# Scores of the 64-wide heads: two heads issued together each second step, with three products in place of four

## The chip, the cores and the metric

The program runs on the 8 cores of one Trainium2 chip, one batch element per core, with no traffic between the cores. The metric is the device time of the slowest core in microseconds (us), the median of several runs.

Each core has a TensorE (PE; its weight loads are listed apart as PEld), a VectorE (DVE), a ScalarE (ACT), a GpSimd (POOL) and a SyncE (SP) that issues the DMAs. Each engine works through its own instructions in order and waits on semaphores.

## What is computed

Seven stages follow each other on an activation x of 256 rows by 512 columns per core: an attention with 16-wide heads (l0), a masked attention with 32-wide heads (l1), an MLP (m1), an attention with 64-wide heads (l2), two masked attentions with 32-wide heads (l3s, l3c) and an MLP (m3). The change is in l2, which in the reference is:

```python
# z1ss = x (256 x 512), u1ss = context (256 x 512), 16 heads of 64, 512 queries, 512 keys
h = W_half @ z1ss[:, half] + Winj_half @ u1ss[:, half]     # two column halves, own weights
q, k, v = split(h)                                         # each 16 x 64 x 512
score = einsum('bndi,bndj->bnij', q + r_w_bias, k) * SCALE
prob = softmax(score)
attn_vec = einsum('bnij,bndj->bndi', prob, v)
x = Wo @ attn_vec + bo + z1ss                              # then normalized over the 256 rows
```

## The kernel before

**Precision.** The products with weights and the scores are done on pairs: each fp32 value is kept as a high and a low part in the type fp32r, whose sum is the value. A weight product is three matmuls (high by high, low by high, high by low; the helper `product`, L419 to L421). The transposes and the product of probabilities and values are plain fp32.

**Stage l2.** A *unit* is the scores of one head for one tile of 128 queries: 128 x 512 values, a whole PSUM bank. There are 64 units. A *chunk* holds q and k of two heads (128 rows) and serves 8 units, so there are 8 chunks. Four units (two heads, two query tiles) make one *mix*, the product with v.

The layout of the stacks is what makes the scores cheap. In `q_stack` a head's 64 high rows stand over its 64 low rows, so that one matmul contracts over 128 rows. In `k_stack` the same 64 rows stand twice, once for the high part (e = 0) and once for the low part (e = 1). A unit is two matmuls of 128 rows by 512 columns (L1426): (q high + q low) by k high, then (q high + q low) by k low. That is all four products.

The first chunk's stacks are made on TensorE by selection matmuls with the 0/1 matrix `spread` (steps ksel, L1327, and qsel, L1333), and copied out of PSUM by ACT and DVE. The ksel matmuls of l2 contract over 64 rows: banks turn0 and turn1 from rows 0 to 63, the bank mix and a score bank from rows 64 to 127. Chunks 1 to 7 go through DRAM: `chunk_parts` to `scratch_q`/`scratch_k` (L739), and from there into the stacks (L716 for q, L721 for k), two DMAs per stack. SP issues these and, in the same queue, the loads of later weights (L651).

**The order.** `PLAN` is a list of steps that every engine walks through. In l2 a step p holds, in this order: score(p); turn(p-3), four 128 x 128 transposes of the probabilities (L1442); mix matmuls of an earlier group (L1477, in steps 0, 1 and 2 of each four; in step 2 twice as many, followed by two transposes of the inverse row sums, L1483); the copies and the bookkeeping of ACT and DVE; soft(p), which is the negated row maximum on DVE (L1115) and exp with its row sum on ACT (L900). In its own order ACT does the copy of turn(p-3) (L910; each fourth is DVE's, L1137), the high part of the mix result (L926, once in four steps), then exp(p). After some steps the projections are inserted: k and q of chunk c + 2 after step 8c + 7 (c up to 5), v after steps 2, 11, 13, 27, 29, 43 and 45 (two after step 2), the output projection after 27, 43 and 59. Each of those is 2.8 us of matmuls. No matmul work is inserted between steps 48 and 59.

**Banks.** Three PSUM banks hold scores (`SCORE_BANKS = 3`) and two hold turns. Before score(u), TensorE waits until exp(u-3) has emptied the bank:

```python
if i >= SCORE_BANKS:
    pe.wait_ge(maxed if st.mask else exped, u - SCORE_BANKS + 1)
bank = ps_score[u % SCORE_BANKS]
```

`unit(i)` says which head and which query tile unit i is. Before, the four units of a mix are (head 0, tile 0), (head 0, tile 1), (head 1, tile 0), (head 1, tile 1).

Of the kernel before, what the change touches and what calls it, by code (L numbers as in the profile page):

```python
# [28 lines left out]
P = 128  # L29
ROWS = 256  # L30
COLS = 512
# [22 lines left out]
TURNED_SLOTS = 12  # L54
# [5 lines left out]
SCORE_BANKS = 3  # L60
# [4 lines left out]
class Attention:  # L65
# [38 lines left out]
    def unit(self, i):  # L104

        m, r = divmod(i, self.mix_units)
        g, part = divmod(m, self.group_mixes)
        n, t = divmod(r, self.tiles_apart)
        n, share = n % (P // self.wide), n // (P // self.wide)
        return g, part * self.mix_tiles + t * self.unit_tiles, n * self.per_tile + share  # L110

# [312 lines left out]
def program(nc, t, out):  # L424
    with ExitStack() as ctx:
# [188 lines left out]
        def stack_count(which, st, c):  # L614

            total = 0
            for kind, s, i in PLAN:
                if kind == which and i % 2 == c % 2 and (kind, s.name, i) not in SPREAD:
                    total += 16 * {16: 8, 32: 4, 64: 2}[s.head_dim]
                    if s is st and i == c:  # L620
                        return total
            raise KeyError((which, st.name, c))
# [17 lines left out]
        with nc.Block() as block:  # L640
            @block.sync
            def _(sp):
# [29 lines left out]
                def stack(kind, st, c):  # L672

                    key = (kind, st.name, c)
                    n, src = CHUNK[key], scratch[key]
                    dst = raw((q_stack if kind == "q" else k_stack)[:, c % 2, :])
                    parts = (0, 0, 1, 1) if kind == "q" else (0, 1, 0, 1)

                    before = UNIT0[st.name] + (c - 1) * st.chunk_units
                    if c < 2 and st is not L0:  # L680
                        before = UNIT0[st.name] - (1 - c) * ATTENTIONS[ATTENTIONS.index(st) - 1].chunk_units
                    if kind == "q" and st is L1:

                        before = UNIT0["l1"]
                    if kind == "q" and st is L0 and c == 1:

                        before = st.chunk_units // 2
                    if before > 0:
                        sp.wait_ge(scored, before)

                    sp.wait_ge(spilled[n % 2], 16 * SPILLS[n])
                    done = stacked[kind, c % 2]
                    if st.head_dim == 16 and kind == "q":

                        stack_padded(src, c, 0, COLS if c == 0 else COLS // 2, done)
                    elif st.head_dim == 16:

                        for e in range(2):
                            for s in range(4):
                                a = 64 * e + 16 * s  # L700
                                sp.dma_start(dst[a:a + 16, :].rearrange("r (j n) -> r j n", j=4),
                                             src[:, parts[s], :].rearrange("(j e r) n -> e r j n", e=2, r=16)[e]
                                             ).then_inc(done, 16)
                    elif st.head_dim == 32:

                        for b in range(2):
                            if b == 1:
                                sp.wait_ge(spilled_second[n % 2], 16 * SECONDS[n])
                            for s in range(4):
                                sp.dma_start(dst[32 * s:32 * s + 32, b * 1024:(b + 1) * 1024].rearrange("r (j n) -> r j n", j=4),  # L710
                                             src[parts[s], b].rearrange("(j r) n -> r j n", r=32)
                                             ).then_inc(done if b == 0 else stacked_second[kind, c % 2], 16)
                    elif kind == "q":

                        for s in range(2):
                            sp.dma_start(dst[64 * s:64 * s + 64, 0:1024].rearrange("r (j n) -> r j n", j=2),  # L716
                                         src[:, s, :].rearrange("(j r) n -> r j n", r=64)).then_inc(done, 16)
                    else:

                        for s in range(2):  # L720
                            sp.dma_start(dst[64 * s:64 * s + 64, :].rearrange("r (j e n) -> r j e n", j=2, e=2),  # L721
                                         src.rearrange("(j r) e n -> r j e n", r=64)).then_inc(done, 16)
# [501 lines left out]
            def _(pe):  # L1224
# [23 lines left out]
                def spread_used(st, which, h):  # L1248

                    if st is L2:  # L1250
                        return [h] if which == "q" else [2 * h, 2 * h + 1]
                    return [h // 2 if st is L0 else h % 4]

                def wait_spread(st):
# [40 lines left out]
                for kind, st, i in PLAN:  # L1295
# [14 lines left out]
                    elif kind in ("ksel", "qsel"):  # L1310
# [13 lines left out]
                        if st is L2 and kind == "k":  # L1324
                            for o in range(4):
                                rows = slice(64 * (o // 2), 64 * (o // 2) + 64)
                                nc.tensor.matmul(banks[o][:, :], spread[rows, high:high + P], chunk2[rows, n % 2, o % 2, :],  # L1327
                                                 start=True, stop=True).then_inc(spread_ready, 1)
                        else:
                            for at, part in parts:  # L1330
                                for o in range(outs):
                                    rows = slice(P // outs * o, P // outs * (o + 1))
                                    ins = nc.tensor.matmul(banks[o][:, :], spread[rows, at:at + P], chunk2[rows, n % 2, part, :],  # L1333
                                                           start=part == 0, stop=part == 1)
                                    if part == 1:
                                        ins.then_inc(spread_ready, 1)
# [42 lines left out]
                    elif kind == "score":  # L1379
# [23 lines left out]
                            pe.wait_ge(stacked_second["q", 1], second_stack_count("q", st, c))  # L1403
                        if i == 2:
                            wait_spread(st)
                        if i >= SCORE_BANKS:

                            pe.wait_ge(maxed if st.mask else exped, u - SCORE_BANKS + 1)
                        bank = ps_score[u % SCORE_BANKS]
                        qs, ks = q_stack[:, c % 2, :], k_stack[:, c % 2, :]  # L1410
                        if st.head_dim == 16:

                            a = (h // 2) * COLS
                            ins = nc.tensor.matmul(bank[:, :], q_stack[:, h % 2, a + tile * P:a + (tile + 1) * P],  # L1414
                                                   ks[:, a:a + COLS], start=True, stop=True)
                        elif st.head_dim == 32:
                            a = ((g % 2) * st.group + h) * ROWS
                            for e in range(st.unit_tiles):
                                b = a + (tile + e) * P
                                ins = nc.tensor.matmul(bank[:, e * ROWS:(e + 1) * ROWS], qs[:, b:b + P], ks[:, a:a + ROWS],  # L1420
                                                       start=True, stop=True)
                        else:
                            b = h * COLS + tile * P
                            for e in range(2):
                                a = (2 * h + e) * COLS
                                ins = nc.tensor.matmul(bank[:, :], qs[:, b:b + P], ks[:, a:a + COLS], start=e == 0, stop=e == 1)  # L1426
                        ins.then_inc(scored, 1)
                    elif kind == "turn":
                        u = UNIT0[st.name] + i
# [14 lines left out]
                    elif kind == "mix":  # L1444
# [22 lines left out]
                        for tl in range(P // st.wide):  # L1467
                            if st is L2:
                                a = (g // 2 % 2) * 1024 + j * 256 + (g % 2) * P + tl * 64
                                slot = (u0 + 2 * tl) % TURNED_SLOTS  # L1470
                                moving = turned[:, slot:slot + 2, j * P:(j + 1) * P]
                                dst = bank[0].rearrange("p (s n) -> p s n", s=2)[tl * st.wide:(tl + 1) * st.wide]
                            else:
                                a = j * 512 + (g * st.group + tl * st.per_tile + part) * st.wide
                                moving = turned[:, (u0 + tl) % TURNED_SLOTS, j * st.mix_cols:(j + 1) * st.mix_cols]
                                dst = bank[0][tl * st.wide:(tl + 1) * st.wide]
                            ins = nc.tensor.matmul(dst, v_sb[:, a:a + st.wide], moving, start=(part == 0 and j == 0),  # L1477
                                                   stop=(part == st.per_tile - 1 and j == st.key_tiles - 1))
# [178 lines left out]
```

## Time and profile before

| | |
|---|---|
| median of 3 runs | 621.94 us (620.35 to 667.29) |
| the profiled execution | 617.73 us |
| its span on the slowest core (core 4) | 615.9 us; the other cores 608.3 to 614.5 us |
| mean granted TensorE clock, core 4 | 0.967 |
| busy shares of core 4 | PE 89%, PEld 71%, DVE 61%, ACT 52%, POOL 51% |
| stage l2 on core 4 | first score at 240.7 us, last at 406.2 us |

The spans run from the first to the last instruction of a core. The profiled execution's own time is that of its slowest core's span with 1.8 us around it. The chain of work that ended last names PE for 58% of the span, DVE for 13%, POOL for 11%.

### The profile page before, as it was taken

What the parts mean: (1) busy time and instruction counts of PE and PEld (TensorE: products, weight loads), DVE (VectorE), ACT (ScalarE), POOL (GpSimd) and SP (SyncE); (2) the same over time, 40 slices, a digit from 0 to 9 for tenths busy, and PEclk for the clock granted to TensorE, in tenths of its full rate; (3) what the DMA queues carried; (4) which work ended last, traced back from release to release, by engine and by line L of the source; (5) the groups of instructions that cost most, each with busy time, mean ns of one, the idle gap of its engine ahead of it and who ended that gap; (6) DMA issues with size and microseconds to landing.
All of it is one profiled execution on the core that took longest, in us unless ns stands there. A gap on an engine that the chain in (4) does not pass through costs nothing.

```text
span 615.9 us, 11634 instructions; the slowest of 8 cores (608.3 to 615.9 us)
## 1 busy us (share of the span) xinstructions
PE 548.2 (89%) x4102; PEld 436.1 (71%) x4102; DVE 374.7 (61%) x830; ACT 317.6 (52%) x799; POOL 314.3 (51%) x399
## 2 busy tenths in 40 slices
PE   3899999958889989999999999887998698778997
PEld 2666667945678779877787787555885497457975
DVE  5778785667564455555655555554569668956532
ACT  2599996486342224545535535541367636853321
POOL 5642000901359999796366355022204994114995
PEclk9999999998899999999999999899798799969999
DMA  7280400396034547976766766400048339602440
GB/s 238 93 191 21 139 1 3 122 234 210 1 94 163 171 136 229 243 231 175 193 197 177 191 181 175 133 2 1 18 138 274 121 103 239 206 1 69 142 166 34
DMA packets 38104, 84.00 MB, mean 136 GB/s; under 512 B 4256, under 2 KB 19232, under 8 KB 38048
## 3 DMA queue, kind: packets, MB, share of 16 engines
q1 hardware_dynamic: 38048, 83.28, 46.4%
q8 instruction: 33, 0.54, 0.4%
q14 instruction: 23, 0.19, 0.1%
HBM read 70.15 MB, written 13.11 MB: 135 GB/s over the span
## 4 chain that ended last, share of the span: by engine, by line
PE 58%; DVE 13%; POOL 11%; issue 7%; DMA 5%; ACT 4%; SPq 2%; POOLq 0%; ACTq 0%; DVEq 0%
POOL w_low L817 10%; PE in L419 8%; PE turn L1442 8%; PE mix L1477 8%; PE in L420 7%; PE in L421 7%; PE score L1426 5%; PE score L1414 3%; DVE score L1124 3%; PE in L1477 3%; DVE probs L1127 2%; DMA q_stack<-scratch_q_l 2%; PE in L1442 2%; ACT probs L900 1%; PE mix L1483 1%
## 5 line engine op out<-in xcount | busy, mean ns | idle before, releaser
L817 POOL TENSOR_TENSOR w_low<-w_raw,w_high 128x256 fp32r<-128x256 f32 x336 | 252.5, 784 | 92.2 <-DVE w_high L1026 88.0
L812 POOL TENSOR_SCALAR w_high<-w_raw 128x1024 fp32r<-128x1024 f32 (+1 forms) x50 | 50.3, 1006 | 193.6 <-PE in L421 119.1
L900 ACT ACTIVATE probs<-score,neg_max 128x512 f32<-128x512 f32 x128 | 88.8, 695 | 34.8 <-DVE neg_max L1115 34.0
L1442 PE MATMUL turn<-ident,probs 128*128 128x128 f32 x560 | 88.9, 283 | 10.4 <-ACT probs L900 10.0
L1442 PEld LDWEIGHTS turn<-ident,probs 128*128 128x128 f32 x560 | 70.8, 146 | 26.0 <-ACT probs L900 13.9
L1115 DVE TENSOR_REDUCE neg_max<-score 128x1 f32<-128x512 f32 x128 | 84.2, 680 | 2.4 <-PE score L1426 2.1
L910 ACT ACTIVATE turned<-turn 128x512 f32<-128x512 f32 x105 | 62.4, 595 | 40.5 <-PE turn L1442 40.3
L1477 PE MATMUL mix<-turned,v 128*32 128x128 f32 (+2 forms) x608 | 56.9, 354 | 3.6 <-issue 2.2
L900 ACT ACTIVATE probs<-probs,neg_max 128x256 f32<-128x256 f32 x96 | 47.8, 500 | 20.8 <-DVE neg_max L1127 20.8
L1426 PE MATMUL score<-k_stack,q_stack 128*128 128x512 f32 x128 | 44.8, 434 | 1.9 <-DMA q_stack<-scratch_q_l 1.9
L419 PE MATMUL in<-x_high,w_high 128*128 128x256 f32 (+1 forms) x132 | 38.9, 294 | 2.1 <-DVE x_low L1035 1.9
L1127 DVE CUSTOM_DVE_ANT_0 probs<-score,mask_add 128x256 f32<-128x256 f32 x96 | 36.5, 421 | 4.3 <-PE score L1420 3.2
L419 PE MATMUL in<-c_high,w_high 128*128 128x256 f32 (+1 forms) x100 | 30.2, 302 | 9.9 <-POOL w_low L817 9.9
L1137 DVE COPY turned<-turn 128x512 f32<-128x512 f32 x35 | 24.1, 689 | 24.4 <-PE turn L1442 24.4
L1026 DVE CAST w_high<-w_raw 128x1024 fp32r<-128x1024 f32 x38 | 34.1, 911 | 7.8 <-DMA w_raw<-in_weights 7.8
L420 PE MATMUL in<-x_low,w_high 128*128 128x256 f32 (+1 forms) x132 | 38.1, 289 | 0.0
L421 PE MATMUL in<-x_high,w_low 128*128 128x256 f32 (+1 forms) x132 | 38.0, 288 | 0.0
L1477 PEld LDWEIGHTS mix<-turned,v 128*32 128x32 f32 (+1 forms) x608 | 23.1, 122 | 20.1 <-issue 14.9
L1073 DVE SCALAR_TENSOR_TENSOR chunk_parts<-in,cols,chunk_parts 128x256 fp32r<-128x256 f32 (+1 forms) x32 | 16.5, 547 | 32.1 <-ACT chunk_parts L870 32.1
L870 ACT ACTIVATE chunk_parts<-in,cols 128x256 fp32r<-128x256 f32 (+1 forms) x32 | 15.5, 522 | 37.0 <-PE in L421 19.9
L934 ACT ACTIVATE q_stack<-score,cols 128x256 fp32r<-128x256 f32 x24 | 11.4, 474 | 43.7 <-PE score L421 43.7
L1414 PE MATMUL score<-k_stack,q_stack 128*128 128x512 f32 x64 | 31.1, 489 | 2.5 <-ACT probs L900 1.2
(184 smaller groups left out, 1365.1 us busy)
## 6 DMA issues: line engine op xcount, KB each, us to landing
w_raw<-in_weights SPq DMA_DIRECT2D x82, 512.0 KB, 6.0
k_stack<-scratch_k_l SPq DMA_DIRECT2D x14, 512.0 KB, 7.9
scratch_k_l<-chunk_parts SPq DMA_DIRECT2D x8, 512.0 KB, 3.7
scratch_q_l<-chunk_parts SPq DMA_DIRECT2D x8, 512.0 KB, 5.0
q_stack<-scratch_q_l SPq DMA_DIRECT2D x14, 256.0 KB, 6.1
k_stack<-scratch_k_l SPq DMA_DIRECT2D x24, 128.0 KB, 4.2
k_stack<-scratch_k_l3c SPq DMA_DIRECT2D x16, 128.0 KB, 3.9
bias_row<-in_bias_rows SPq DMA_DIRECT2D x5, 256.0 KB, 6.1
```

The costliest lines, as they stand in the source:

```text
L419: nc.tensor.matmul(out, lhs[0], rhs[0], start=start, stop=False)
L420: nc.tensor.matmul(out, lhs[0], rhs[1], start=False, stop=False)
L421: return nc.tensor.matmul(out, lhs[1], rhs[0], start=False, stop=stop)
L812: nc.gpsimd.tensor_scalar(high, src, 1.0, 1.0, ALU.mult, ALU.mult).then_inc(w_high, 1)
L817: ins = nc.gpsimd.tensor_tensor(low[:, at_part], src[:, at_part], raw(high)[:, at_part], ALU.subtract)
L900: ins = nc.scalar.activation(probs[:, u % PROB_SLOTS, e * st.keys:(e + 1) * st.keys], src[:, e * st.keys:(e + 1) * st.keys], ACT.Exp, scal ...
L910: nc.scalar.activation(turned[:, u % TURNED_SLOTS, :], turn_bank(st, i)[:, :], ACT.Copy).then_inc(kept_act, 1)
L1115: nc.vector.tensor_reduce(neg_max[:, u % MAX_SLOTS, 0:st.unit_tiles], s, AX.X, ALU.max, negate=True).then_inc(maxed, 1)
L1414: ins = nc.tensor.matmul(bank[:, :], q_stack[:, h % 2, a + tile * P:a + (tile + 1) * P], ks[:, a:a + COLS], start=True, stop=True)
L1426: ins = nc.tensor.matmul(bank[:, :], qs[:, b:b + P], ks[:, a:a + COLS], start=e == 0, stop=e == 1)
L1442: ins = nc.tensor.transpose(turn_bank(st, i)[:, a:a + P], probs[:, u % PROB_SLOTS, b:b + P], ident[:, :])
L1477: ins = nc.tensor.matmul(dst, v_sb[:, a:a + st.wide], moving, start=(part == 0 and j == 0), stop=(part == st.per_tile - 1 and j == st.key_ ...
```

## The change

`unit(i)` is reordered for l2, so that units 2n and 2n + 1 are the two heads of one query tile. TensorE then does nothing in the score part of an odd step, and in an even step u issues both units: a full 128-row matmul by k high for each head, and then, for each head, one matmul over only the 64 rows that hold q high, by k low. The product q low by k low is no longer made. For the two 64-row matmuls to lie in different halves of the array, the second head's q high must stand in rows 64 to 127; its stack has high and low swapped, both in the selection (qsel) and in the DMAs, which become four per q stack. The wait ahead of the pair is for the exp of unit u - 2, since the second unit of the pair takes the bank that u - 2 used; and it is there from step 2 on. The strides in which mix reads the turned probabilities follow the new order.

```diff
@@ unit @@
         n, t = divmod(r, self.tiles_apart)
+        if self.group == 2:
+            t, n = divmod(r, self.group)
@@ SP, q stack @@
                         for s in range(2):
-                            sp.dma_start(dst[64 * s:64 * s + 64, 0:1024].rearrange("r (j n) -> r j n", j=2),
-                                         src[:, s, :].rearrange("(j r) n -> r j n", r=64)).then_inc(done, 16)
+                            for h in range(2):
+                                a = 64 * (s if h == 0 else 1 - s)
+                                sp.dma_start(dst[a:a + 64, h * COLS:(h + 1) * COLS], src[64 * h:64 * h + 64, s, :]).then_inc(done, 16)
@@ spread_used @@
-                        return [h] if which == "q" else [2 * h, 2 * h + 1]
+                        return [0, 1] if which == "q" else [0, 1, 2, 3]
@@ PE, qsel @@
+                                    if st is L2 and o == 1:
+                                        b = low if part == 0 else high
@@ PE, score @@
-                        if i >= SCORE_BANKS:
-                            pe.wait_ge(maxed if st.mask else exped, u - SCORE_BANKS + 1)
+                        if st is L2 and i % 2 == 1:
+                            continue
+                        ahead = u + 1 if st is L2 else u
+                        if i >= SCORE_BANKS or (st is L2 and i):
+                            pe.wait_ge(maxed if st.mask else exped, ahead - SCORE_BANKS + 1)
...
-                            b = h * COLS + tile * P
-                            for e in range(2):
-                                a = (2 * h + e) * COLS
-                                ins = nc.tensor.matmul(bank[:, :], qs[:, b:b + P], ks[:, a:a + COLS], start=e == 0, stop=e == 1)
+                            for h in range(2):
+                                a, b = 2 * h * COLS, h * COLS + tile * P
+                                nc.tensor.matmul(ps_score[(u + h) % SCORE_BANKS][:, :], qs[:, b:b + P], ks[:, a:a + COLS],
+                                                 start=True, stop=False)
+                            for h in range(2):
+                                a, b, rows = (2 * h + 1) * COLS, h * COLS + tile * P, slice(64 * h, 64 * h + 64)
+                                nc.tensor.matmul(ps_score[(u + h) % SCORE_BANKS][:, :], qs[rows, b:b + P], ks[rows, a:a + COLS],
+                                                 start=False, stop=True).then_inc(scored, 1)
+                            continue
@@ PE, mix @@
-                                slot = (u0 + 2 * tl) % TURNED_SLOTS
-                                moving = turned[:, slot:slot + 2, j * P:(j + 1) * P]
+                                slot = u0 % TURNED_SLOTS + tl
+                                moving = turned[:, slot:slot + 3:2, j * P:(j + 1) * P]
```

The order of TensorE at the start of l2, before. `score2<-ident` are eight transposes that only keep the engine at work; 48 product rows for v follow the last row and are not shown.

```order
L1246 MATMUL score2<-ident 128x128 x8
L1426 MATMUL score2<-k_stack,q_stack 128x512 [waits spread_taken_dve,spread_taken_act]
L1426 MATMUL score2<-k_stack,q_stack 128x512
L1426 MATMUL score0<-k_stack,q_stack 128x512 [waits spread_taken_dve,spread_taken_act]
L1426 MATMUL score0<-k_stack,q_stack 128x512
L1426 MATMUL score1<-k_stack,q_stack 128x512 [waits spread_taken_act,spread_taken_dve]
L1426 MATMUL score1<-k_stack,q_stack 128x512
```

The same place with the change (L1438 is a 128-row matmul, L1442 here a 64-row one).

```order
L1250 MATMUL score2<-ident 128x128 x8
L1438 MATMUL score2<-k_stack,q_stack 128x512 [waits spread_taken_dve,spread_taken_act]
L1438 MATMUL score0<-k_stack,q_stack 128x512
L1442 MATMUL score2<-k_stack,q_stack 128x512
L1442 MATMUL score0<-k_stack,q_stack 128x512
L1438 MATMUL score1<-k_stack,q_stack 128x512 [waits spread_taken_dve,spread_taken_act,exped]
L1438 MATMUL score2<-k_stack,q_stack 128x512
L1442 MATMUL score1<-k_stack,q_stack 128x512
L1442 MATMUL score2<-k_stack,q_stack 128x512
```

Before, three units stand ahead of the v projections and none of them waits for an exp. Now four units stand there, and between the first and the second pair is a wait for the first unit's exp (`exped`), with nothing of TensorE in between.

The order of TensorE over two steps in the run of units without inserted projections (units 52 and 53), before:

```order
L1426 MATMUL score0<-k_stack,q_stack 128x512 [waits exped]
L1426 MATMUL score0<-k_stack,q_stack 128x512
L1442 MATMUL turn1<-ident,probs 128x128 [waits kept_act,exped]
L1442 MATMUL turn1<-ident,probs 128x128 x3
L1477 MATMUL mix<-turned,v 64x256 [waits kept_dve,kept_act,mix_taken]
L1477 MATMUL mix<-turned,v 64x256
L1426 MATMUL score1<-k_stack,q_stack 128x512 [waits exped]
L1426 MATMUL score1<-k_stack,q_stack 128x512
L1442 MATMUL turn0<-ident,probs 128x128 [waits kept_act,exped]
L1442 MATMUL turn0<-ident,probs 128x128 x3
L1477 MATMUL mix<-turned,v 64x256 x2
```

With the change (L1460 is the transpose, L1495 the mix):

```order
L1438 MATMUL score0<-k_stack,q_stack 128x512 [waits exped]
L1438 MATMUL score1<-k_stack,q_stack 128x512
L1442 MATMUL score0<-k_stack,q_stack 128x512
L1442 MATMUL score1<-k_stack,q_stack 128x512
L1460 MATMUL turn1<-ident,probs 128x128 [waits kept_act,exped]
L1460 MATMUL turn1<-ident,probs 128x128 x3
L1495 MATMUL mix<-turned,v 64x256 [waits kept_dve,kept_act,mix_taken]
L1495 MATMUL mix<-turned,v 64x256
L1460 MATMUL turn0<-ident,probs 128x128 [waits kept_act,exped]
L1460 MATMUL turn0<-ident,probs 128x128 x3
L1495 MATMUL mix<-turned,v 64x256 x2
```

The four score matmuls stand together, the last two of them in 64 rows; between the first mix and the second turn there is no score any more. Turns and mixes keep their places.

## Rows read from the trace of the kernel before

**Rows 1.** busy time (PE, PEld, DVE, ACT, POOL), clock: l2, after a stall.

```profile
240.00:408.00 168.00, 165.72 (x1155) 129.17 (x1153) 94.32 (x181) 85.89 (x200) 95.07 (x125) 0.99 0.67 183
390.00:392.00 2.00, 2.00 (x10) 0.94 (x9) 0.69 (x1) 1.22 (x3) 0.00 (x0) 0.60 0.78 311
```

**Rows 2.** timeline of TensorE in l2: start, length (us), line, operation, shape.

```profile
301.21 0.62 PE L1426 MATMUL score<-k_stack,q_stack 128*128 128x512 f32 x2
301.67 0.60 PE L1442 MATMUL turn<-ident,probs 128*128 128x128 f32 x4
302.20 0.65 PE L1477 MATMUL mix<-turned,v 128*64 128x256 f32 x4
302.78 0.73 PE L1426 MATMUL score<-k_stack,q_stack 128*128 128x512 f32 x2
303.35 0.60 PE L1442 MATMUL turn<-ident,probs 128*128 128x128 f32 x4
...
380.37 0.60 PE L1442 MATMUL turn<-ident,probs 128*128 128x128 f32 x4
380.72 0.71 PE L1426 MATMUL score<-k_stack,q_stack 128*128 128x512 f32 x2
```

**Rows 3.** timeline of TensorE, two neighbours in the output projection.

```profile
308.21 0.40 PE L421 MATMUL in<-mixed_high,w_low 128*128 128x512 f32 x1
308.45 0.40 PE L419 MATMUL in<-mixed_high,w_high 128*128 128x512 f32 x1
```

**Rows 4.** timeline of TensorE around the 64-row matmuls of ksel in l2.

```profile
232.37 0.28 PE L421 MATMUL in<-x_high,w_low 128*128 128x256 f32 x1
232.58 0.50 PE L1327 MATMUL turn<-chunk_parts,spread 64*128 64x512 f32 x1
232.59 0.50 PE L1327 MATMUL mix<-chunk_parts,spread 64*128 64x512 f32 x1
232.92 0.39 PE L1327 MATMUL turn<-chunk_parts,spread 64*128 64x512 f32 x1
...
233.25 0.39 PE L419 MATMUL in<-c_high,w_high 128*128 128x256 f32 x1
233.47 0.28 PE L420 MATMUL in<-c_low,w_high 128*128 128x256 f32 x1
```

**Rows 5.** timeline of weight loads after 64-row and after 32-row matmuls.

```profile
233.25 0.19 PEld L419 LDWEIGHTS in<-c_high,w_high 128*128 128x128 f32 x1 [0.36 <-issue]
...
20.02 0.64 PEld L1246 LDWEIGHTS score<-ident 128*128 128x128 f32 x6 [0.37 <-issue]
```

**Rows 6.** timelines of PE, DVE, ACT at the first units of l2.

```profile
240.68 1.64 PE L1426 MATMUL score<-k_stack,q_stack 128*128 128x512 f32 x6
242.16 0.28 PE L419 MATMUL in<-w_high,c_high 128*128 128x256 f32 x1
...
241.53 1.88 DVE L1115 TENSOR_REDUCE neg_max<-score 128x1 f32<-128x512 f32 x3
...
242.25 0.69 ACT L900 ACTIVATE probs<-score,neg_max 128x512 f32<-128x512 f32 x1
```

**Rows 7.** timelines of ACT in step 52, and of DVE in step 51.

```profile
382.29 0.59 ACT L910 ACTIVATE turned<-turn 128x512 f32<-128x512 f32 x1
...
383.08 0.69 ACT L900 ACTIVATE probs<-score,neg_max 128x512 f32<-128x512 f32 x1
383.65 0.21 ACT L900 ACTIVATION_READ_ACCUMULATOR probs<-score,neg_max 128x1 f32 x1
...
380.10 0.42 DVE L1154 COPY inv_cols<-mix 128x256 f32<-128x256 f32 x1 [0.42 <-PE mix L1483]
380.56 0.42 DVE L1158 TENSOR_TENSOR mixed<-mix,inv_cols 128x256 f32<-128x256 f32 x1
```

**Rows 8.** timelines of SP (q stack, chunk 7) and TensorE (unit 56).

```profile
381.45 1.22 SPq L716 DMA_DIRECT2D q_stack<-scratch_q_l  x2
...
389.46 0.73 PE L1426 MATMUL score<-k_stack,q_stack 128*128 128x512 f32 x2 [1.94 <-DMA q_stack<-scratch_q_l]
```

More of the change, by code:

```diff
@@ L618, in stack_count @@
                 if kind == which and i % 2 == c % 2 and (kind, s.name, i) not in SPREAD:
-                    total += 16 * {16: 8, 32: 4, 64: 2}[s.head_dim]
+                    total += 16 * {16: 8, 32: 4, 64: 4 if which == "q" else 2}[s.head_dim]
                     if s is st and i == c:
@@ L1332, in _ @@
                                     rows = slice(P // outs * o, P // outs * (o + 1))
-                                    ins = nc.tensor.matmul(banks[o][:, :], spread[rows, at:at + P], chunk2[rows, n % 2, part, :],
+                                    if st is L2 and o == 1:
+                                        b = low if part == 0 else high
+                                    else:
+                                        b = at
+                                    ins = nc.tensor.matmul(banks[o][:, :], spread[rows, b:b + P], chunk2[rows, n % 2, part, :],
                                                            start=part == 0, stop=part == 1)
```

## The prediction

> **What bounds the kernel now.** The page's busy shares came first: PE 89% against 61% for the next engine. That is a mean over seven stages, so I then read l2 alone. Of the 168 us from 240 to 408, TensorE is busy 165.7, at a granted clock of 0.99 (2.4 GHz), while DVE has 94 and ACT 86 [rows 1]. The columns there are the stretch, its length, the five engines, the clock, the DMA share and GB/s. So in l2 whatever TensorE's queue gains or loses reaches the end one for one, and the timeline of TensorE has the prices. A busy share hides one thing: a matmul's record overlaps the next one's, so a price is the distance from start to start.
>
> From such distances [rows 2]:
> - Two score matmuls of 512 columns: 301.21 to 301.67, 0.46, or 0.23 each. The output projection has the same step, 308.21 to 308.45 [rows 3].
> - The same two right after a mix: 302.78 to 303.35, 0.57. Their first weight load isn't hidden, 0.11.
> - Four transposes: 0.35 if a score follows (380.37 to 380.72), 0.53 if a mix follows (301.67 to 302.20).
>
> So the change from 128 x 128 matmuls to the 64-column matmuls of mix costs 0.18 going in and at least 0.11 coming out, in a kernel where no engine is late at that point.
>
> **What the change removes.** A pair of units had four full matmuls; it now has two full and two 64-row ones. If the two halves run side by side, they take the time of one. The trace has that case: the ksel matmuls, also 64 rows by 512 columns in fp32r. They start at 232.58 and 232.59 in different banks, the second two at 232.92 [rows 4]. They do run side by side. One matmul, 0.23, is saved per pair, 32 x 0.23 = 7.4 us for 32 pairs.
>
> **What it adds on TensorE.** The 64-row matmuls stand between full ones: turns always follow, full matmuls precede. The ksel block gives the price of that round trip. From the last full 256-column matmul (232.37) to the second one behind the block (233.47) are 1.10 us [rows 4]. In it lie two 256-column matmuls (0.12 each, half of 0.23) and two side-by-side pairs (2 x 0.23). Left are 1.10 - 0.24 - 0.46 = 0.40, that is 0.20 in and 0.20 out. Is that the shape, or the semaphore waits that stand at the same places? The weight loads answer: behind the block PEld sits idle for 0.36 with no one named, and the same 0.37 comes at 20.02 ahead of the transposes that keep the engine at work, which have no wait at all [rows 5]. Ordinary turns, which do wait, show no such gap behind a score (303.35 follows at once). So I charge it to the shape.
>
> Per pair: + 0.40 - 0.23 = + 0.17. For 32 pairs: **+5.4 us**. In an odd step the mix is now followed by a turn where a score stood; the way out of the mix costs there what it cost before the score, so that edit is nothing.
>
> The Trainium skill's page "TensorEngine Tiling (Array Packing)", section Key Properties, says that changing the tiling mode, and not just the tile, drains the TensorE. The 0.40 of the ksel block agrees. By it the pair loses; without it the sum would have -7.4 in place of +5.4.
>
> **What the new wait adds.** There are three score banks, and a pair needs two. So the pair at u waits for exp(u-2), two steps old, where a score waited for one three steps old. Queued behind that wait are the turns, the mixes and every projection.
>
> *At step 2.* Before, three units ran from 240.68, none waiting, and v began at 242.16. Now pair 0 is through at about 240.68 + 0.11 + 0.46 + 0.20 + 0.23 = 241.7, and nothing but the next pair follows. That needs exp(0). The reduces run at 0.63 each [rows 6], so the first is done about 0.15 + 0.63 after 241.7, at 242.5; exp with its row sum takes 0.78 (383.08 to 383.86, [rows 7]), which gives 243.3, and 0.1 for the semaphore. TensorE stands from 241.7 to 243.4: **+1.7**. Before, the first exp began at 242.25 [rows 6], and no one waited for it.
>
> *At step 6.* Steps 3 to 7 have no mixes yet. From pair 4 on TensorE has 1.09 (0.46 + 0.20 + 0.23 + 0.20) and two turns of 0.35, 1.8 us. exp(4) comes behind the copy of turn(1) in ACT's order: turn(1) ends at 1.09 + 0.35 + 0.15 = 1.6, the copy adds 0.48 and exp 0.78, and with the semaphore it is 3.0. A stall of 1.2, less some 0.2 that ACT costs there already: **+1.0**.
>
> *In steady state.* From a pair to the next TensorE has 1.09, two turns and two mixes, the exposed load and the changes of shape for the mixes: twice 1.68 (302.78 to 303.35, + 0.53, + 0.58) plus 0.17, some 3.5. ACT does copy, high part and exp back to back from 382.29 to 383.86 [rows 7], 1.57; begun 1.6 behind the pair's start, exp is ready at 3.2 to 3.3. So it is nearly a tie. DVE has two operations of 0.42 for the mix result ahead of one reduce in four [rows 7], which can push exp back by some 0.4. An inserted projection of 2.8 us hides all of this; that covers the pairs at steps 0, 8, 12 and 14 of each 16. Of the four open pairs I charge one with 0.4, four times in l2: **+1.6**. Bounds: 0 (the tie holds) and 16 x 0.5 = 8.
>
> **The q stacks.** A stack is four DMAs of half the size instead of two. Two issues took 1.22 us of SP [rows 8], so seven chunks cost SP between 0 (issue time goes by size) and 7 x 1.22. For chunks 1 to 6 the stacks land long before their use. Chunk 7 has no projection in the eight steps before it, and TensorE stood 1.94 us for it at unit 56 [rows 8]. Its last part can now be issued up to 1.2 later, while TensorE comes 4 x 0.17 + 0.4 = 1.1 later. The stall is between unchanged and 1.1 shorter; I take **-0.6**. The weight loads queued behind in SP have no one waiting for them in l2.
>
> The other edits have one answer. The wait for all first-chunk copies at unit 0 is met, since q and v projections lie between (TensorE busy without a gap). The strided read of the turned slots and the swapped selection keep count and shape.
>
> **Sum.** 5.4 + 1.7 + 1.0 + 1.6 - 0.6 = +9.1 us. The profiled execution would go from 617.73 to 626.8. It was 4.2 below the median shown, so against the median it is 621.94 + 9.1 = **631.0 us**, 1.5% slower. A measurement of this kernel can tell about 2% from no change, so this counts as the same.
>
> **Rivals.**
>
> *The shape change is free or nearly so between back-to-back matmuls* (chance 0.13). Then -7.4 stands, with the waits: -7.4 + 3.7 = -3.7, and a shorter pair makes the waits a little worse, some 619. For it: at both ends of the ksel block stand waits that could have cost part of the 0.40. Against: 20.02, and the 0.18 going into mix. In the Trainium skill, "TensorE: Matmul & The Clock Gate", section Measured speedup vs the span model, counts a set of row tiles as one matmul and about 4 ns per further tile, with nothing for getting in and out. That is this rival.
>
> *The pair's wait binds everywhere* (0.12). Place: each of the 16 pairs with no projection ahead; price: 0.6 more each, as both reduces and both exps of a pair now arrive together behind the copies, +9.6 and 640 us. It decides from the point where exp(u-2) lies over 3.5 us behind its pair. For it: my own estimate has only 0.2 to spare. Against: DVE and ACT have 44% of l2 to spare. This one ends slower by over 2%.
>
> *The halves don't run side by side in this place* (0.08): 32 x 0.23 = +7.4 more, 638. Against it is the one row pair of ksel.
>
> *The clock falls in the new stalls* (0.10). After the 1.94 us stall at unit 56 the granted clock was 0.60 between 390 and 392 [rows 1], between the two levels of 1.2 and 2.4 GHz, and the steps ran some 1.4 us late in all. Twice that is +2.8, 634.
>
> The forecast itself has 0.57, with 626 to 635 as its own range.
>
> **Range and chances.** Leaving out the fastest part of the first rival and the slowest of the second, 620 to 639 holds 8 in 10. Over 634.4 (slower by 2%) lie the second and third rival, nearly half of the fourth and a small part of the forecast: 0.12 + 0.07 + 0.04 + 0.05 = 0.28. Under 609.5 nothing that I see reaches: 0.02. The rest is 0.70.
>
> **What would show it.** In the profile after: 64 matmuls of 128 rows and 64 of 64 rows for the scores; the two 64-row ones of a pair starting together; 0.34 to 0.45 from them to the turn, against 0.23 if the shape is free; about 1.1 us from a pair's first matmul to its turn where 0.92 stood for two units. A TensorE gap of 1.5 to 1.9 us before the second pair, one of about 1 at the fourth, waiting for ACT's probs. First to last score some 9 us more than 165.5. If that stretch is shorter than before, the shape change was free; if PE waits for probs add up to over 8 us, the second rival holds.

## The result, and the profile after

The changed kernel took 628.55 us as the median of 4 runs (627.12 to 640.54) against 621.14 us for the kernel before on the same chip. The ratio is 1.0128, with a 95% interval of 1.0085 to 1.0170. That is +7.4 us where +9.1 was forecast, on the forecast side, inside the range, and under the 2% of "slower". Some runs (640.54 here, 667.29 of the kernel before) fell into a slower state of the chip; the medians count them and the ratios do not, so a ratio and a difference of medians can part by up to 1 us. The profiled execution's span went from 615.9 to 625.3 us (cores from 616.5 to 625.3).

The time is lost in l2. From the first score matmul to the last transposes of the row sums (L1483 before, L1501 after), from start to start, a core took 170.4 us before and 178.45 after, each the median of the eight cores, so +8.0. I call this the *l2 stretch* below.

The first rows are TensorE's timeline at the start of l2, and answer to [rows 6].

```profile
240.70 0.71 PE L1438 MATMUL score<-k_stack,q_stack 128*128 128x512 f32 x2
241.35 0.50 PE L1442 MATMUL score<-k_stack,q_stack 64*128 64x512 f32 x2
243.52 0.70 PE L1438 MATMUL score<-k_stack,q_stack 128*128 128x512 f32 x2 [1.68 <-ACT probs L904]
244.16 0.50 PE L1442 MATMUL score<-k_stack,q_stack 64*128 64x512 f32 x2
...
251.78 1.09 PE L1460 MATMUL turn<-ident,probs 128*128 128x128 f32 x8
253.95 0.70 PE L1438 MATMUL score<-k_stack,q_stack 128*128 128x512 f32 x2 [1.08 <-ACT probs L904]
```

The first pair runs from 240.70, and TensorE then stands until 243.52, waiting for ACT's exp: 1.68 idle. Before, nothing waited here. The same comes back at step 6 (253.95), 1.08 idle. Forecast were gaps of 1.7 and 1.2.

ACT and DVE in that gap, to see who is late:

```profile
241.88 1.29 DVE L1119 TENSOR_REDUCE neg_max<-score 128x1 f32<-128x512 f32 x2 [0.24 <-PE score L1442]
...
242.60 0.69 ACT L904 ACTIVATE probs<-score,neg_max 128x512 f32<-128x512 f32 x1 [0.45 <-DVE neg_max L1119]
243.19 0.19 ACT L904 ACTIVATION_READ_ACCUMULATOR probs<-score,neg_max 128x1 f32 x1
```

DVE reduces from 241.88, 0.24 after it became idle, exp starts at 242.60 and its row sum ends at 243.38. It is a chain through three engines; none of them has other work that holds it up.

Now from the run of steps without inserted projections (from unit 52 on), TensorE's timeline, then its weight loads for the first pair. It answers to [rows 2] and [rows 5].

```profile
386.90 0.71 PE L1438 MATMUL score<-k_stack,q_stack 128*128 128x512 f32 x2
387.54 0.50 PE L1442 MATMUL score<-k_stack,q_stack 64*128 64x512 f32 x2
387.97 0.66 PE L1460 MATMUL turn<-ident,probs 128*128 128x128 f32 x4
388.56 0.65 PE L1495 MATMUL mix<-turned,v 128*64 128x256 f32 x4
389.14 0.66 PE L1460 MATMUL turn<-ident,probs 128*128 128x128 f32 x4
389.73 0.65 PE L1495 MATMUL mix<-turned,v 128*64 128x256 f32 x4
390.55 0.73 PE L1438 MATMUL score<-k_stack,q_stack 128*128 128x512 f32 x2 [0.17 <-ACT probs L904]
...
387.54 0.19 PEld L1442 LDWEIGHTS score<-k_stack,q_stack 64*128 64x128 f32 x2 [0.36 <-issue]
387.97 0.42 PEld L1460 LDWEIGHTS turn<-ident,probs 128*128 128x128 f32 x4 [0.25 <-issue]
```

The two 64-row matmuls are one line, "x2", of length 0.50, which is the length of a single one: they start together. From the pair's first matmul to the turn are 1.07 us (386.90 to 387.97). Both changes of shape show as idle weight loads with no one named, 0.36 ahead of the 64-row loads and 0.25 ahead of the turn's. From 389.14 on, the second step of the pair, only the turn and the mix are left. At 390.55 a pair waits 0.17 for an exp: the near tie that the forecast called.

The waits of TensorE in l2 in total, on core 7, in us, times and longest:

```profile
PEld score L1442 <- issue: 12.0, 32, 0.7
...
PE score L1438 <- ACT probs L904: 3.3, 5, 1.7
```

Of the 3.3 us for exps, 2.8 are the two gaps at the start; all other pairs together wait 0.5. Over the eight cores this total is 2.9 to 3.7, against none in the kernel before.

Last, the q stack of chunk 7 on SP and the first pair of that chunk, and the clock behind both stalls on this core (columns as in [rows 1]). These rows answer to [rows 8] and the second of [rows 1].

```profile
386.20 2.34 SPq L721 DMA_DIRECT2D q_stack<-scratch_q_l  x4
...
396.02 1.06 PE L1438 MATMUL score<-k_stack,q_stack 128*128 128x512 f32 x2 [1.90 <-DMA q_stack<-scratch_q_l]
...
244.50:250.00 5.50, 5.50 (x48) 5.41 (x47) 1.38 (x2) 0.78 (x2) 5.42 (x8) 1.00 0.87 194
396.00:400.00 4.00, 3.98 (x14) 1.86 (x15) 0.69 (x1) 1.13 (x4) 0.00 (x0) 0.57 0.41 165
```

Four issues take 2.34 us where two took 1.22. The stall at this pair is 1.90 us on this core and 0 to 2.6 on the others, about as before (0 to 2.1). Behind it the granted clock was 0.57, between its levels of 1.2 and 2.4 GHz; behind the new gap of 1.68 it was 1.00.

That holds for core 7, but not for all. The gap ahead of the second pair is 1.68 on every core, and behind it the granted clock fell on cores 3 and 4. Core 3, behind a second pair that starts at 241.37:

```profile
242.00:245.00 3.00, 3.00 (x13) 2.56 (x13) 0.69 (x1) 0.78 (x2) 2.92 (x5) 0.50 0.98 206
```

From the second pair to the next turn are 8.26 and 8.24 us on these two cores and 6.78 to 6.83 on the other six, so the fall costs 1.4 to 1.5 us. In the changed kernel's second profile (after_again) it is four cores of eight, at 8.25 to 8.36 us.

### The profile page after: what moved, and what is told of

Read it like the earlier page. It is cut to its first block, busy times and chain, and to the rows that moved or that the text cites. A ratio compares the mean times of both kernels' runs of the same rounds, so it can differ in the third digit from the quotient of the medians.

```text
span 625.3 us, 11659 instructions; the slowest of 8 cores (616.5 to 625.3 us)
## 1 busy us (share of the span) xinstructions
PE 551.9 (88%) x4102; PEld 428.0 (68%) x4102; DVE 375.6 (60%) x830; ACT 318.3 (51%) x799; POOL 315.1 (50%) x399
## 4 chain that ended last, share of the span: by engine, by line
PE 56%; DVE 10%; POOL 10%; DMA 8%; issue 7%; ACT 5%; SPq 3%; POOLq 0%; ACTq 0%; DVEq 0%
POOL w_low L821 10%; PE in L422 8%; PE turn L1460 8%; PE in L423 8%; PE in L424 8%; PE mix L1495 6%; PE score L1427 3%; PE in L1495 3%; DMA w_raw<-in_weights 3%; PE score L1438 2%; SPq L713 2%; PE score L1442 2%; DMA scratch_q_l<-chunk_parts 2%; ACT probs L904 2%; PE in L1460 1%
## 5 line engine op out<-in xcount | busy, mean ns | idle before, releaser
L1460 PE MATMUL turn<-ident,probs 128*128 128x128 f32 x560 | 90.9, 288 | 10.7 <-ACT probs L904 10.4
L1460 PEld LDWEIGHTS turn<-ident,probs 128*128 128x128 f32 x560 | 66.5, 145 | 30.5 <-ACT probs L904 14.9
L1495 PE MATMUL mix<-turned,v 128*32 128x128 f32 (+2 forms) x608 | 57.6, 361 | 3.7 <-issue 1.5
L1495 PEld LDWEIGHTS mix<-turned,v 128*32 128x32 f32 (+1 forms) x608 | 23.3, 123 | 20.3 <-issue 14.4
L1427 PE MATMUL score<-k_stack,q_stack 128*128 128x512 f32 x64 | 31.0, 488 | 3.1 <-ACT probs L904 1.6
L1433 PE MATMUL score<-k_stack,q_stack 128*128 128x256 f32 x96 | 23.2, 331 | 11.2 <-DMA q_stack<-scratch_q_l 3.4
```

Source lines behind the costliest of these rows:

```text
L1460: ins = nc.tensor.transpose(turn_bank(st, i)[:, a:a + P], probs[:, u % PROB_SLOTS, b:b + P], ident[:, :])
```

## The experiments

All ratios are against the kernel before on the same chip. "l2 stretch" is the median of eight cores in one profiled execution; for the kernel before there is one such profile, so the stretches compare executions on different chips. "Without waits" is the median of the stretch less the idle time for exps and for the q stack, over those cores whose granted clock fell in neither place; these cores agree within 0.7 us in every kernel. The last column counts the cores whose clock fell behind the gap ahead of the second pair.

| kernel | ratio (95% interval) | l2 stretch | PE idle for exps in l2 | without waits | clock fell |
|---|---|---|---|---|---|
| before | 1 | 170.4 | 0 | 169.8 | 0 |
| changed | 1.0128 (1.0085 to 1.0170) | 178.45 | 3.25 | 173.6 | 2 |
| e1_pairs_full | 1.0070 (1.0041 to 1.0098) | 174.3 | 3.5 | 169.9 | 0 |
| e2_single_halves | 1.0305 (1.0277 to 1.0334) | 191.9 | 0 | 191.9 | 0 |
| e3_v_moved | 1.0087 (1.0056 to 1.0118) | 176.15 | 1.6 | 173.4 | 0 |
| e4_halves_by_mix | 1.0065 (1.0044 to 1.0087) | 174.35 | 3.6 | 169.5 | 4 |
| e5_four_dmas | 1.0021 (0.9998 to 1.0044) | 171.15 | 0 | 169.8 | 0 |
| e6_both_moves | 1.0018 (0.9998 to 1.0038) | 172.35 | 2.35 | 169.6 | 0 |
| after_again (changed) | 1.0134 (1.0097 to 1.0171) | 179.0 | 3.3 | 173.6 | 4 |

### The pair without the 64-row shape

```diff
-                                a, b, rows = (2 * h + 1) * COLS, h * COLS + tile * P, slice(64 * h, 64 * h + 64)
+                                a, b, rows = (2 * h + 1) * COLS, h * COLS + tile * P, slice(0, P)
```

> The changed kernel with the second matmul of each unit over all 128 rows again (four products): pairs, bank wait and four-DMA q stacks stay, no 64-row matmul is left in the scores. Theory (the shape change costs about 0.36 per pair and 0.23 is saved; the rest of the loss is the pair's waits): about +3.3 us on the kernel before (ratio 1.005), that is 4 us under the changed kernel; the gap of 1.7 us before the second pair stays about as it is. Rival (the shape change is free and the whole loss of 7.4 us is the wait for two-step-old exps and the DMAs): the saving of 7.4 us is lost on top, +15 us, ratio 1.024.

Measured: 623.33 against 619.89 us, ratio 1.0070, so +4.3 us (3.4 between the medians). One more matmul per pair than the changed kernel, and some 4 us faster. TensorE at the same place as above (units 52 to 55; here L1442 is a 128-row matmul):

```profile
385.90 0.70 PE L1438 MATMUL score<-k_stack,q_stack 128*128 128x512 f32 x2
386.44 0.63 PE L1442 MATMUL score<-k_stack,q_stack 128*128 128x512 f32 x2
386.91 0.60 PE L1460 MATMUL turn<-ident,probs 128*128 128x128 f32 x4
387.44 0.65 PE L1495 MATMUL mix<-turned,v 128*64 128x256 f32 x4
...
389.55 0.50 PE L1438 MATMUL score<-k_stack,q_stack 128*128 128x512 f32 x1 [0.29 <-ACT probs L904]
```

Four full matmuls take 1.01 us up to the turn, and the turn 0.53 up to the mix: 1.54. With the 64-row pair it is 386.90 to 388.56, 1.66. So the saved matmul costs 0.12 net, 32 x 0.12 = 3.8 us; without waits the stretches differ by 3.7 (173.6 less 169.9). The remaining 3.9 us over the kernel before are the 3.5 us of waiting for exps and 0.4 for the q stack; without waits the pairs of full matmuls cost nothing (169.9 against 169.8). The rival that laid everything to the waits is out. The gap ahead of the second pair is 1.45 here, and the clock fell behind it on none of the eight cores.

### Twice the trips, nothing saved

```diff
+                                rows = slice(0, P) if e == 0 else slice(0, 64)
-                                ins = nc.tensor.matmul(bank[:, :], qs[:, b:b + P], ks[:, a:a + COLS], start=e == 0, stop=e == 1)
+                                ins = nc.tensor.matmul(bank[:, :], qs[rows, b:b + P], ks[rows, a:a + COLS], start=e == 0, stop=e == 1)
```

> The kernel before in its old order, with the second matmul of each unit over the 64 rows of q high only (the product low by low is left out), one head at a time: 64 trips into the 64-row shape and back, nothing side by side, nothing saved, waits three steps old. Theory (0.36 to 0.40 per round trip): 64 x 0.36 to 64 x 0.40 = +23 to +26 us, ratio 1.037 to 1.041. Rival (the shape is free, the loss came from waits): 0, ratio 1.00.

Measured: 638.56 us, ratio 1.0305, +18.9 us; the l2 stretch is 21.5 longer, on every core within 0.1. There are no waits for exps or the q stack in it, so a round trip costs (191.9 - 169.8) / 64 = 0.345 us, a little less than the 0.36 to 0.40 that I expected, and the total missed the expected 23 to 26. A quarter of the multiplications is left out, no wait is added, and the kernel is 3% slower: what is left to charge is the shape. The time of the slowest core gained less than the median stretch, because before the slowest core was one with a stall at unit 56 (core 4, stretch 173.3), and that stall is gone on all cores here.

```profile
306.79 0.90 PE L1427 MATMUL score<-k_stack,q_stack 128*128 128x512 f32 x2
307.62 0.66 PE L1443 MATMUL turn<-ident,probs 128*128 128x128 f32 x4
308.04 0.36 PE L419 MATMUL in<-c_high,w_high 128*128 128x256 f32 x1
```

One unit, a full and a 64-row matmul: 0.83 to the turn, where two full ones took 0.56 in this position; the turn is 0.42 to the next product, against 0.35. Together that is 0.34, in one place.

The same position before:

```profile
306.76 0.71 PE L1426 MATMUL score<-k_stack,q_stack 128*128 128x512 f32 x2
307.32 0.60 PE L1442 MATMUL turn<-ident,probs 128*128 128x128 f32 x4
307.67 0.48 PE L419 MATMUL in<-mixed_high,w_high 128*128 128x512 f32 x1
```

### The projections between the first pairs

```diff
-    inserts = {2: [("v", L2, 0), ("v", L2, 1)]}
+    inserts = {1: [("v", L2, 0)], 5: [("v", L2, 1)]}
```

> The changed kernel with the two first v projections moved: one after step 1 and one after step 5 of l2, in place of both after step 2, so that each stands between a pair and the wait for that pair's first exp. Theory (the gaps of 1.7 and 1.1 us there are real cost): 2.8 us less than the changed kernel, +4.6 us on before, ratio 1.0075, and TensorE's idle time for exps under 1 us in l2. Rival (the gaps come back at the next wait, as DVE and ACT are the bound of that stretch): within 0.5 us of the changed kernel, 1.012.

Measured: 625.14 us, ratio 1.0087, +5.4. The stretch is 2.3 us shorter than the changed kernel's (2.85 against after_again), and the idle time for exps is halved.

```profile
239.87 0.72 PE L1438 MATMUL score<-k_stack,q_stack 128*128 128x512 f32 x2
240.51 0.50 PE L1442 MATMUL score<-k_stack,q_stack 64*128 64x512 f32 x2
...
243.85 0.63 PE L1438 MATMUL score<-k_stack,q_stack 128*128 128x512 f32 x2
...
246.59 0.70 PE L1438 MATMUL score<-k_stack,q_stack 128*128 128x512 f32 x2 [1.10 <-ACT probs L904]
...
251.39 0.63 PE L1438 MATMUL score<-k_stack,q_stack 128*128 128x512 f32 x2
```

The first gap is filled: between 240.51 and 243.85 runs a v projection. The second gap is gone too (251.39 follows a projection), but the pair at step 4 now waits 1.10 for exp(2) (246.59), since the projection that used to hide it has moved. So the expectation of under 1 us idle missed: one gap of about 1.1 stays, at another place. A filled gap comes back one for one: without waits the stretch is the changed kernel's (173.4 against 173.6). With the first gap gone, the clock fell behind the second pair on none of the eight cores.

### The 64-row pair next to the mix

A helper `halves(st, i)` issues the two 64-row matmuls; for units from 8 on it is called in the turn step:

```diff
+                            if i < 8:
+                                halves(st, i)
...
                         ins.then_inc(turned_ready, 1)
+                        if st is L2 and (i + TURN_LAG) % 2 == 0 and 8 <= i + TURN_LAG < st.units:
+                            halves(st, i + TURN_LAG)
```

> The changed kernel with the two 64-row matmuls of a pair issued behind the turn of the same step, directly ahead of the 64-column mix, from unit 8 on: one change of shape fewer for 28 pairs. Theory (each change costs some 0.18, a change from one tiled shape to another no more than one from full): 28 x 0.18 = 5.0 us less than the changed kernel, less up to 1.5 us more waiting as the scores come 0.35 us later: +3 to +4 us on before, ratio 1.005 to 1.007. Rival (the exps bind, since the tie of 3.5 us is lost): equal to the changed kernel or slower, 1.012 to 1.02, with TensorE's idle time for exps in l2 up from 3 to over 8 us.

Measured: 623.86 us, ratio 1.0065, +4.0. The stretch is 4.1 us shorter than the changed kernel's, 0.15 per moved pair, with the same matmuls; without waits it is 169.5, no longer than before (169.8). The idle time for exps went only from 3.25 to 3.6.

```profile
387.11 0.73 PE L1448 MATMUL score<-k_stack,q_stack 128*128 128x512 f32 x2
387.68 0.60 PE L1468 MATMUL turn<-ident,probs 128*128 128x128 f32 x4
388.20 0.50 PE L1306 MATMUL score<-k_stack,q_stack 64*128 64x512 f32 x2
388.63 0.65 PE L1505 MATMUL mix<-turned,v 128*64 128x256 f32 x4
389.22 0.66 PE L1468 MATMUL turn<-ident,probs 128*128 128x128 f32 x4
...
390.75 0.50 PE L1448 MATMUL score<-k_stack,q_stack 128*128 128x512 f32 x1 [0.29 <-ACT probs L904]
```

The order is now full pair, turn, 64-row pair, 64-column mix. The turn has 0.52 to the 64-row pair, as much as a turn had to the mix (0.53 before and in e1), and that pair 0.43 to the mix: two changes in a row where there were three. From the 64-row pair to the 64-column mix are 0.43, of which one matmul's 0.23 is work, so that change costs 0.20, about what the one from the full turn to the mix cost (0.18).

### Four DMAs alone, both moves, and the changed kernel again

The edit of the four DMAs alone; the count of finished DMAs that the engines wait for is raised with it and not shown. The version with both moves joins the two edits above, and the last is the changed kernel as it is.

```diff
                         for s in range(2):
-                            sp.dma_start(dst[64 * s:64 * s + 64, 0:1024].rearrange("r (j n) -> r j n", j=2),
-                                         src[:, s, :].rearrange("(j r) n -> r j n", r=64)).then_inc(done, 16)
+                            for h in range(2):
+                                sp.dma_start(dst[64 * s:64 * s + 64, h * COLS:(h + 1) * COLS], src[64 * h:64 * h + 64, s, :]).then_inc(done, 16)
```

> The kernel before with one part of the change alone: each q stack of l2 in four DMAs of half the size in place of two, rows as before. Theory (SP has 1.2 us more to issue per chunk, hidden but for chunk 7, where TensorE already waits 0 to 2 us): 0 to +1.2 us, ratio 1.000 to 1.002, with the idle time before unit 56 up by at most 1.2 us. Rival (the DMAs carry a good part of the 7.4 us): over +2.5 us, ratio 1.004 or more.

> The changed kernel with both moves: the v projections after steps 1 and 5, and the 64-row matmuls behind the turn, ahead of the mix. Theory (the two prices are apart from each other and add): about 2.4 + 3.8 us less than the changed kernel, +1 to +2 us on before, ratio 1.001 to 1.004. Rival (with the gaps at the start gone the later exps bind elsewhere): no better than the halves' move alone, 1.0065.

> The changed kernel as it is, on the same chip and against the same runs of before as the two others. Theory: ratio 1.010 to 1.014, and the stretch from the first score matmul of l2 to the last transposes of the row sums 7 to 8 us longer than in before, as the median of the cores. No rival says otherwise; it gives the distance to the others without a change of chip.

Measured: four DMAs alone 1.0021 (0.9998 to 1.0044), +1.3 us and not clear of nothing. TensorE's idle time for the q stack was larger on seven of eight cores, with a median of 1.25 us where it was 0.5, in one profiled execution of each. On core 0 it was 2.7:

```profile
PE score L1426 <- DMA q_stack<-scratch_q_l: 2.7, 1, 2.7
```

Without waits the stretch is that of before (169.8), so the four DMAs cost nothing else in l2.

Both moves together: 619.12 against 617.53 us, 1.0018 (0.9998 to 1.0038), the changed kernel 625.51 us and 1.0134 beside them. The two prices add: 1.0134 less 1.0018 is 7.2 us, and the moves alone had 2.3 to 2.9 and 3.9 to 4.7 us, by ratio or by stretch, against the one or the other run of the changed kernel. That version equals the kernel before; it doesn't beat it.

The changed kernel again has its ratio in the expected range, but its stretch of 179.0 is 8.6 us over the one of before, where 7 to 8 was expected. Without waits it is the same 173.6; the rest is the clock, which fell behind the first gap on four cores here and on two in the first profile.

## Why the prediction came out

*The halves run side by side: right.* One line "x2" from 387.54, one matmul's time for both.

*The price of the shape: right in kind, too high.* The term was 0.40 per round trip less 0.23, +5.4 us. In place the net is 0.12 per pair, +3.7 us (e1 against the changed kernel, without waits), so some 0.35 per trip; e2 has the same. The mis-sized term is the 0.17 per pair. The way from the pair to its turn was near the forecast, 1.07 against 1.09; but four full matmuls take 1.01 there (e1) and not the 0.92 that I set against it, and the turn behind the 64-row pair takes 0.06 more than behind a full one, which I had not counted. The 0.40 that I read from the ksel block is 0.05 above what a trip costs in the scores. Its first matmul and the first product behind it had waits of their own, and I had compared only the way out with a case without waits; whether these waits are the 0.05, no run here shows.

*The wait at steps 2 and 6: right.* Gaps of 1.7 and 1.2 were forecast, the second at a price of 1.0; 1.68 and 1.08 idle were measured, and e3 gives back what a filled gap is worth.

*The wait in steady state: too high.* Forecast +1.6 from one open pair of four waiting 0.4. Measured are 0.5 us in all. The near tie of 3.3 against 3.5 us did hold: the wait of 0.17 at 390.55 is one of three small ones. What I had added for the mix result on DVE can be seen in that cycle: its two operations (386.74 and 387.20) stand ahead of the reduce at 387.54, ACT waits 0.48 for it, and the pair at 390.55 then waits 0.17, where I had put 0.4. The second rival, the wait at every open pair, would have needed 0.6 at each of 16.

*The q stacks: missed, small.* The forecast was -0.6, a shorter stall because TensorE comes later. In the changed kernel the median stall is 0.5 us, as before. An issue costs SP 0.585 us at 128 KB and 0.61 at 256 KB, so the last part is issued 1.1 us later, near the upper of my two ends. In e5, where TensorE doesn't come later, the median stall is 0.75 longer, with one profile of each.

*The clock: a term that the sum lacked.* I had it as a rival at 0.10 and at nothing in the sum. Behind the 1.68 us gap it fell on 2 of 8 cores, and counting after_again and e4, where the gap is as long, on 10 of 24, at 1.4 to 1.6 us each; behind e1's 1.45 on 0 of 8, and with the gap filled (e3, e6) on 0 of 16. Behind the second gap of 1.08 it never fell. The slowest core of the first profile, core 7, is not one of them, and that of after_again, core 1, is; how much of the device time it is, no run here separates.

*Together.* As the mean of the eight cores the l2 stretch grew by 7.8 us: 3.7 for the shape, 3.3 for all waits for exps, 0.2 for the q stack and 0.6 for the falls of the clock, behind the first gap on two cores and behind unit 56 on two, where before it was one. The median of the device time has +7.4, the forecast had +9.1: the shape and the steady wait were put too high, the q stack and the clock too low, and the misses partly cancel.

*The rivals.* Free change of shape: e1 and e2 rule it out, by 4 and 19 us. The Trainium skill's "TensorE: Matmul & The Clock Gate", section Measured speedup vs the span model, counts a set of row tiles as one matmul plus some 4 ns per further tile. The two tiles here do start together, but the pair between full matmuls cost 0.12 us more than with four full ones, where that count alone would have it 0.23 cheaper. The Trainium skill's "TensorEngine Tiling (Array Packing)", section Key Properties, has it that a change of tiling mode drains the TensorE. These traces agree, with weight loads idle for 0.36 and 0.25 us at the two changes and 0.35 us per trip. Halves one after the other: ruled out by the trace. The pair's wait everywhere: 0.5 us in all of it. The clock falling in the new stalls: it came true in part, as above.

## What to carry to other kernels

Half-height matmuls that run side by side save a matmul, but between full matmuls they pay for a trip into the shape and back: here a trip cost 0.35 us and one saved matmul of 512 columns gives 0.23, so one pair per trip loses. By these two numbers, two saved matmuls on one trip would gain 0.1 us; that is an estimate that no run here tried. Put what must be tiled next to what is already tiled; that alone was worth 4 us with the same work. And when two units are issued together, so that the second needs a bank one step sooner, count what stands between the pair and its own wait in the first steps of the stage, where no other work is in the queue yet.

## What the runs showed of the hardware that I had not expected

Of these q-stack DMAs, an issue took SP 0.585 us at 128 KB and 0.61 us at 256 KB. The same stall of 1.68 us at the same place of l2 was followed by a granted clock of 1.00 on 14 cores and by a fall on 10 (core 3 above: 0.50 for 3 us), over the changed kernel's two profiles and e4's; what decides between them, no run here shows. Behind unit 56 the clock fell on core 4 of the kernel before, after 1.94 us, and not on core 3, after 2.1. In e2 the l2 stretch came out at 191.9 to 192.0 us on all eight cores, with no stall for DMAs, where the kernel before spread over 3.6 us and the changed one over 4.0; without waits the cores whose clock didn't fall agree within 0.2 and 0.6 us.
